# Adding the old recurrent states on VectorE in fp32 instead of by identity products in PSUM, with one staging tile for the attention output

## The chip, the cores and the metric

The kernel runs on one Trainium2 chip, on its eight cores, one batch row of the input each. The cores exchange nothing; each runs the same program on its own 4096 x 1024 slice. The metric is the device time of the slowest core in microseconds. A core has five engines that run side by side, each with its own queue in order: TensorE (PE, matrix products into PSUM), VectorE (DVE), ScalarE (ACT), GpSimd (POOL) and SyncE (SP), which here issues nearly all DMAs. They are held together by semaphores alone, written out by hand.

## The reference, cut to what matters

`x` is 8 x 4096 x 1024, there are 16 heads of width 64. After a layer norm, a gated recurrence over the 4096 tokens (the attention part) and a feed-forward net with ternary weights are added to `x`.

```python
xn = _layernorm(x)
q, k, v = proj(W_q), proj(W_k), proj(W_v)
aK, aC = sigmoid(proj(Wg_K, bg_K)), sigmoid(proj(Wg_C, bg_C))
def step(carry, inp):                      # one token, every head
    S_K, C_QV, G = carry                   # three 64 x 64 states, zero at the start
    S_K_gated = (aK_t[..., :, None] * aK_t[..., None, :]) * S_K
    C_QV_prev = aC_t[..., None] * C_QV
    k_t_C = einsum('bhk,bhkv->bhv', k_t, C_QV_prev)
    G    = aK_t[..., None] * G + k_t[..., :, None] * k_t_C[..., None, :]
    S_K  = S_K_gated + k_t[..., :, None] * k_t[..., None, :]
    C_QV = C_QV_prev + q_t[..., :, None] * v_t[..., None, :]
    S_C  = einsum('bhij,bhjv->bhiv', S_K, C_QV)
    o_t  = einsum('bhk,bhkv->bhv', q_t, S_C - G)
    return (S_K, C_QV, G), o_t
attn = outs @ W_o
ffn  = gelu(xn @ ternary(W1).T + b1) @ ternary(W2).T + b2   # FF = 4096
return x + attn + ffn
```

## The kernel before

The program has two parts with a barrier between them. Part A computes layer norm, projections, the recurrence and the attention output, and turns the feed-forward weights to ternary bf16 on the side. Part B is the feed-forward net. The change touches part A only.

**The recurrence in chunks.** The 4096 tokens are cut into 32 chunks of 128 (`c`), and the 16 heads into two groups of eight (`g`), which gives 64 half-chunks, `n = 2c + g`. Inside a chunk the recurrence is turned into products with causal masks; between chunks only the three states go on. They lie in SBUF in bf16 as `SCG`, 768 columns for each group: 256 for S_K, 256 for C_QV, 256 for G, with eight heads packed as two partition halves times four column blocks.

**One half-chunk is four steps on TensorE**, each answered by the other engines:
- `step_a` (L456, L467) forms two score blocks in `pU` and `pB`. DVE masks them into `U_sb` and `B_sb` (L756, two instructions each).
- `step_b` (L481, L490) adds the part that comes from the old S_K and the masked part in `pT`. DVE makes `F_sb` of it (L772).
- `step_c` (L501, L509, L517) makes a third block in `pU`, masked by DVE to `M_sb` (L756), and `pB`, copied by ACT to `Wn_sb` (L657, L658).
- `step_d` sums the output in `pT` (L527, L529, L541, L548; copied by ACT to `attn`, L664) and the new states in `pS` (S_K and C_QV, 512 columns) and in the upper half of `pB[0]` (G, 256 columns) by L563, L566 and L569. The old states go into the same sums as identity products: two of 512 columns (L534, one for each partition half) and two of 256 columns (L554). DVE then multiplies each sum by its decay into `SCG` (L788, L790, L792).

PE waits for `s_st` (the new `SCG`) ahead of L481 (of the half-chunk before the last) and ahead of L534 (of the last one), and for `s_Gst` (the sum of G has been read) ahead of L467.

**What lies between the steps.** After each of the eight steps of a chunk, PE runs pieces of dense work, in an order written out by hand in `gap_units`: gate projections (`g`), cumulated gates (`cum`), V (`v`), Q and K for two chunks at a time (`q`, `k`), a column sum (`col`) and the output projection (`wo`, L443). All share two PSUM banks `pD` in turn, so each piece waits until the piece two before it has been copied away by ACT. The gaps of even and odd chunks differ. The last chunk has only the `wo` pieces of chunk 30 left in its gaps.

**The side work.** In nine slots of every two chunks (`tern_slots`), a piece of the feed-forward weights is loaded to `wstage` by SP, and in the second half of them scaled and rounded on DVE (`to_int`, L798), shifted on ACT (`from_int`, L652), clipped on DVE (L804) and stored by SP. The engines' queues are in order, so an engine that waits in a slot holds what stands behind it.

**The attention output** `wo` of chunk `cc` is copied by ACT to `out_sb[cc % 2]` in two halves (L627) and stored by SP to `ypart` (L278), at a place in SP's queue that `sync_a` fixes: for odd `cc` in the following even chunk behind step 6, for even `cc` at the end of the following odd chunk. ACT waits for the store of two chunks earlier.

Of the kernel before, what the change touches and what calls it, by code (L numbers as in the profile page):

```python
# [80 lines left out]
def build(T=4096):  # L81
# [23 lines left out]
    with contextlib.ExitStack() as ctx:  # L105
# [24 lines left out]
                                              ("U", "B", "TF", "M", "W", "O", "ST")]  # L130
        s_Um, s_Bm, s_F, s_Mm, s_Gst, s_st = [sem("s_" + n) for n in
                                              ("Um", "Bm", "F", "Mm", "Gst", "st")]
        s_Wn, s_Oe = sem("s_Wn"), sem("s_Oe")
# [43 lines left out]
        with contextlib.ExitStack() as ctxA:  # L177
# [22 lines left out]
            Wn_sb = sbA("Wn_sb", [128, 2 * 256], BF16)  # L200
            SCG = sbA("SCG", [128, 2 * WCOLS], BF16)
            R_sb = sbA("R_sb", [128, 512], BF16)
            SS = [sbA("SS%d" % i, [128, 512], F32) for i in range(2)]
            EAst = [sbA("EAst%d" % i, [128, 8], F32) for i in range(2)]
            ERst = [sbA("ERst%d" % i, [128, 8], F32) for i in range(2)]
            attn = [sbA("attn%d" % i, [128, D], BF16) for i in range(2)]
            out_sb = [sbA("out_sb%d" % i, [128, D], BF16) for i in range(2)]
            wstage = [sbA("wstage%d" % i, [128, D], F32) for i in range(2)]
# [23 lines left out]
            def four(ap, n):  # L232
                return ap.rearrange("p (a n) -> p a n", n=n)
# [9 lines left out]
            def sync_a(e):  # L243
# [32 lines left out]
                def store_yp(cc):  # L276
                    e.wait_ge(s_ev, dense.ev[("wo", cc, 1)])
                    e.dma_start(dyp[L * cc:L * (cc + 1), :],  # L278
                                out_sb[cc % 2][:, :]).then_inc(q_yp[cc % 2], 16)

# [88 lines left out]
            def tensor_a(e):  # L369
# [152 lines left out]
                def step_d(c, g):  # L522
                    n = 2 * c + g
                    for i in range(4):
                        for q in range(2):
# [4 lines left out]
                                     stop=False, tile_position=(64 * q, 64 * q), skip_group_check=True)  # L530
                    if n > 0:
                        e.wait_ge(s_st, n)
                    for q in range(2):
                        e.matmul(pS[64 * q:64 * (q + 1), :], identb[:, 64 * q:64 * (q + 1)],  # L534
                                 SCG[:, WCOLS * g:WCOLS * g + 512], start=True, stop=False,
                                 tile_position=(0, 64 * q), skip_group_check=True)
                    e.wait_ge(s_Mm, n + 1)
# [14 lines left out]
                    mm.then_inc(s_O, 1)  # L552
                    for q in range(2):
                        e.matmul(pB[0][64 * q:64 * (q + 1), 256:512], identb[:, 64 * q:64 * (q + 1)],  # L554
                                 SCG[:, WCOLS * g + 512:WCOLS * g + 768], start=False, stop=False,
                                 tile_position=(0, 64 * q), skip_group_check=True)
                    e.wait_ge(q_zt[c % 2], 16 * (c // 2 + 1))
                    for i in range(4):
                        for q in range(2):
# [6 lines left out]
                            e.matmul(pS[64 * q:64 * (q + 1), 64 * i:64 * (i + 1)], kt, kt,  # L566
                                     start=False, stop=False,
                                     tile_position=(0, 64 * q), skip_group_check=True)
# [20 lines left out]
            def scalar_a(e):  # L589
                def evict(u):  # L590
# [24 lines left out]
                    elif kind == "cum":  # L615
                        g, h = u[2], u[3]
                        if g == 0 and h == 0 and cc > 0:
                            e.wait_ge(s_PR, cc)
                            e.wait_ge(s_R, cc)
                        e.activation((EA, ERKn[cc % 2])[g][:, 512 * h:512 * (h + 1)], src[:, :], AF.Exp,  # L620
                                     scale=-1.0)
                        e.activation((IAKp, IRZ)[g][cc % 2][:, 512 * h:512 * (h + 1)], src[:, :], AF.Exp,  # L622
                                     scale=1.0).then_inc(s_ev, 1)
                    else:
                        if u[2] == 0 and cc >= 2:
                            e.wait_ge(q_yp[cc % 2], 16 * (cc // 2))
                        e.activation(out_sb[cc % 2][:, 512 * u[2]:512 * (u[2] + 1)], src[:, :],  # L627
                                     AF.Copy).then_inc(s_ev, 1)
# [77 lines left out]
            def vector_a(e):  # L706
# [74 lines left out]
                def step_d(c, g):  # L781
                    n = 2 * c + g
                    at = WCOLS * g
                    ea = EAst[c % 2][:, 4 * g:4 * g + 4].unsqueeze(2).to_broadcast([128, 4, 64])
                    er = ERst[c % 2][:, 4 * g:4 * g + 4].unsqueeze(2).to_broadcast([128, 4, 64])
                    e.wait_ge(s_ss, c + 1)
                    e.wait_ge(s_ST, n + 1)
                    e.tensor_tensor(four(SCG[:, at + 512:at + 768], 64), four(pB[0][:, 256:512], 64),  # L788
                                    ea, ALU.mult).then_inc(s_Gst, 1)
                    e.tensor_tensor(SCG[:, at:at + 256], pS[:, 0:256],  # L790
                                    SS[c % 2][:, 256 * g:256 * (g + 1)], ALU.mult)
                    e.tensor_tensor(four(SCG[:, at + 256:at + 512], 64), four(pS[:, 256:512], 64),  # L792
                                    er, ALU.mult).then_inc(s_st, 1)
# [292 lines left out]
```

## Time and profile before

| | us |
|---|---|
| median of 3 runs (2139.72 to 2145.66) | 2140.71 |
| the profiled execution's own time | 2139.94 |
| its span on the slowest core (6) | 2138.4 |
| spans of the eight cores | 2129.2 to 2138.4 |

| core 6, stretch | PE busy | DVE busy | ACT busy | granted PE clock |
|---|---|---|---|---|
| 400 to 700 us (part A, chunks in steady order) | 274.92 of 300 | 169.70 | 178.52 | 0.99 |
| 1146 to 1164 us (last chunk) | 13.15 of 18 | 10.73 | 2.42 | 0.63 |
| 1174 to 1220 us (between the parts) | 0 of 46 | 0 | 0 | 0.50 |
| 1220 to 2138 us (part B) | 890.61 of 918 | 121.09 | 243.89 | 0.99 |

Busy times are of one engine in one stretch; a busy share says nothing alone about what a step waits for. The trace was taken in one execution, so its durations are set against that execution's own time. In the timeline rows "x8" means eight like instructions merged into one row, whose time is from the first start to the last end. "PE" times of matrix products run from the start of one to its modelled end, and neighbours overlap, so what an instruction costs is read from start to start.

### The profile page before, as it was taken

What the parts mean: (1) busy time and instruction counts of PE and PEld (TensorE: products, weight loads), DVE (VectorE), ACT (ScalarE), POOL (GpSimd) and SP (SyncE); (2) the same over time, 40 slices, a digit from 0 to 9 for tenths busy, and PEclk for the clock granted to TensorE, in tenths of its full rate; (3) what the DMA queues carried; (4) which work ended last, traced back from release to release, by engine and by line L of the source; (5) the groups of instructions that cost most, each with busy time, mean ns of one, the idle gap of its engine ahead of it and who ended that gap; (6) DMA issues with size and microseconds to landing.
All of it is one profiled execution on the core that took longest, in us unless ns stands there. A gap on an engine that the chain in (4) does not pass through costs nothing.

```text
span 2138.4 us, 46034 instructions; the slowest of 8 cores (2129.2 to 2138.4 us)
## 1 busy us (share of the span) xinstructions
PE 1915.2 (90%) x18208; PEld 1245.0 (58%) x18368; DVE 753.7 (35%) x1307; ACT 892.8 (42%) x1676; POOL 40.0 (2%) x43
## 2 busy tenths in 40 slices
PE   3699989999999989898997169999999999999999
PEld 1466546665556546565564146666666666666665
DVE  2154545555566656666654012111111111111010
ACT  3255665656655665656643022222222222222222
POOL 1000000000000000000000000000000000000000
PEclk9899999999999999999998589999999999999999
DMA  9954445444454556455511991111111111111100
GB/s 177 177 124 109 121 129 144 113 120 128 126 141 142 154 163 183 136 158 157 154 36 41 199 202 62 60 60 51 59 60 60 60 60 60 60 60 60 60 21 21
DMA packets 226056, 225.02 MB, mean 105 GB/s; under 512 B 170260, under 2 KB 170420, under 8 KB 225848
## 3 DMA queue, kind: packets, MB, share of 16 engines
q1 hardware_dynamic: 219464, 208.95, 35.9%
q0 software_dynamic: 6384, 13.11, 3.9%
q8 instruction: 153, 2.51, 0.5%
q14 instruction: 55, 0.45, 0.1%
HBM read 143.38 MB, written 50.33 MB: 91 GB/s over the span
## 4 chain that ended last, share of the span: by engine, by line
PE 77%; ACT 6%; SPq 5%; issue 4%; DMA 4%; DVE 3%; another core or an unknown queue 0%; ACTq 0%; DVEq 0%; POOL 0%; POOLq 0%
PE pD L420 11%; PE pD L991 10%; PE pD L401 10%; PE pU L977 10%; PE pB L977 10%; PE pT L991 5%; PE pS L991 5%; PE pD L443 4%; SPq L944 2%; SPq L941 2%; DMA wgc_sb<-wgc 2%; PE pD L429 2%; ACT spC L632 1%; ACT IAKp L622 1%; DMA wstage<-w 1%
## 5 line engine op out<-in xcount | busy, mean ns | idle before, releaser
L1003 ACT ACTIVATE h_fm<-pU,b_sb 128x256 bf16<-128x256 f32 x256 | 121.3, 474 | 538.8 <-PE pU L977 538.7
L977 PE MATMUL pU<-xnB_fm,W1T 128*128 128x256 bf16 x2048 | 246.2, 274 | 49.8 <-DMA W1T<-w1scr 49.8
L977 PEld LDWEIGHTS pU<-xnB_fm,W1T 128*128 128x128 bf16 x2048 | 201.0, 98 | 77.4 <-issue 50.2
L977 PE MATMUL pB<-xnB_fm,W1T 128*128 128x256 bf16 x2048 | 244.7, 273 | 0.0
L991 PE MATMUL pD<-W2T,h_fm 128*128 128x512 bf16 x1008 | 222.8, 379 | 0.8
L977 PEld LDWEIGHTS pB<-xnB_fm,W1T 128*128 128x128 bf16 x2048 | 200.6, 98 | 23.3
L991 PEld LDWEIGHTS pD<-W2T,h_fm 128*128 128x128 bf16 x1024 | 100.4, 98 | 120.7
L1003 ACT ACTIVATE h_fm<-pB,b_sb 128x256 bf16<-128x256 f32 x256 | 121.3, 474 | 102.4 <-PE pB L977 102.4
L1031 DVE TENSOR_TENSOR outB_sb<-pT,xB_sb 128x512 f32<-128x512 f32 x16 | 11.1, 691 | 356.8 <-PE pT L991 356.8
L613 ACT ACTIVATE e_scr<-pD 128x512 f32<-128x512 f32 x128 | 75.5, 596 | 136.1 <-PE pD L420 133.6
L991 PE MATMUL pT<-W2T,h_fm 128*128 128x512 bf16 x496 | 111.7, 384 | 21.7 <-DMA W2T<-w2scr 20.9
L420 PE MATMUL pD<-wv_sb,xn_fm 128*128 128x512 bf16 x464 | 118.7, 394 | 13.8 <-ACT IAKp L622 8.4
L420 PE MATMUL pD<-wgc_sb,xn_fm 128*128 128x512 bf16 x511 | 124.8, 388 | 5.0 <-issue 2.6
L401 PE MATMUL pD<-xn_fm,wq_sb 128*128 128x256 bf16 x1024 | 121.5, 275 | 3.6 <-ACT out_sb L627 0.9
L756 DVE TENSOR_TENSOR M_sb<-pU,consts_s 128x512 bf16<-128x512 f32 x128 | 82.5, 686 | 117.7 <-PE pU L501 117.7
L401 PE MATMUL pD<-xn_fm,wk_sb 128*128 128x256 bf16 x1024 | 118.8, 275 | 4.9 <-DMA wk_sb<-wk 4.9
L420 PE MATMUL pD<-wgk_sb,xn_fm 128*128 128x512 bf16 x511 | 122.2, 382 | 0.8
L443 PE MATMUL pD<-wo_sb,attn 128*128 128x512 bf16 x495 | 115.3, 381 | 3.2 <-DVE ERKn L744 2.2
L991 PE MATMUL pS<-W2T,h_fm 128*128 128x512 bf16 x496 | 112.3, 379 | 0.8
L401 PEld LDWEIGHTS pD<-xn_fm,wk_sb 128*128 128x128 bf16 x1024 | 98.5, 99 | 19.8 <-issue 5.2
L401 PEld LDWEIGHTS pD<-xn_fm,wq_sb 128*128 128x128 bf16 x1024 | 97.6, 99 | 18.3 <-issue 6.0
L1012 DVE TENSOR_TENSOR xB_sb<-xB_sb,yp_sb 128x1024 f32<-128x1024 f32 x32 | 39.1, 1222 | 195.5 <-DMA yp_sb<-ypart 195.5
(124 smaller groups left out, 2543.3 us busy)
## 6 DMA issues: line engine op xcount, KB each, us to landing
wstage<-w SPq DMA_DIRECT2D x128, 512.0 KB, 4.9
x_sb<-x SPq DMA_DIRECT2D x32, 512.0 KB, 4.7
xB_sb<-x SPq DMA_DIRECT2D x32, 512.0 KB, 4.5
y<-outB_sb SPq DMA_DIRECT2D x32, 512.0 KB, 3.0
xnpart<-xn_fm SPq DMA_DIRECT2D x16, 512.0 KB, 3.5
ypart<-out_sb SPq DMA_DIRECT2D x32, 256.0 KB, 3.0
w1scr<-wout SPq DMA_DIRECT2D x32, 256.0 KB, 4.9
w2scr<-wout SPq DMA_DIRECT2D x32, 256.0 KB, 4.6
```

Source lines behind the costliest of these rows:

```text
L401: mm = e.matmul(out[:, 256 * b:256 * (b + 1)], w[:, D * k + 128 * j:D * k + 128 * (j + 1)], xn_fm[cc % 2][:, 256 * k:256 * (k + 1)], start ...
L420: mm = e.matmul(out[:, :], xn_fm[(cc // 2) % 2][:, at:at + 128], W[n][:, D * k + 512 * h:D * k + 512 * (h + 1)], start=(kind == "v" and k ...
L429: mm = e.matmul(out[:, 128 * j:128 * (j + 1)], sp[g][:, 512 * h + 128 * j:512 * h + 128 * (j + 1)], maski, start=(j == 0), stop=(j == 3), ...
L443: mm = e.matmul(out[:, :], attn[cc % 2][:, 128 * k:128 * (k + 1)], W["wo"][:, D * k + 512 * h:D * k + 512 * (h + 1)], start=(k == 0), stop ...
L613: e.activation(e_scr[:, 512 * h:512 * (h + 1)], src[:, :], AF.Exp, scale=-1.0).then_inc(s_ev, 1)
L756: return e.tensor_tensor(four(dst, 128), four(src[:, :], 128), mask[:, None, :].to_broadcast([128, 4, 128]), ALU.mult)
L941: e.dma_start(W1T[:, FF * d_:FF * (d_ + 1)], dw1s[:, 128 * d_:128 * (d_ + 1)], transpose=True).then_inc(q_w1t, 16)
L944: e.dma_start(W2T[:, D * f_:D * (f_ + 1)], dw2s[:, 128 * f_:128 * (f_ + 1)], transpose=True).then_inc(q_w2t, 16)
L977: mm = e.matmul(out, W1T[:, FF * k + 128 * fc:FF * k + 128 * (fc + 1)], xnB[ti % 2][:, 256 * k:256 * (k + 1)], start=(k == 0), stop=(k == ...
L991: mm = e.matmul(f2_banks[r][:, :], h_fm[:, at:at + 128], W2T[:, D * fc + 512 * (r % 2):D * fc + 512 * (r % 2) + 512], start=(fc == 0), sto ...
L1003: e.activation(h_fm[:, 256 * fc:256 * (fc + 1)], f1_banks[fc % 4][:, 0:256], AF.Gelu, bias=b1_sb[:, fc:fc + 1]).then_inc(s_h, 1)
L1012: e.tensor_tensor(xc, xc, yp_sb[:, (cc % 2) * D:(cc % 2 + 1) * D], ALU.add).then_inc(s_half, 1)
```

## The change

In `step_d` PE no longer runs L534 and L554. The sums in `pS` start afresh (`start=(i == 0)` on the first product), and those in `pB[0]` go on without the old G. DVE adds the old states: two new instructions write `sumst`, a new fp32 tile of 768 columns, as PSUM plus `SCG` (256 columns for G, 512 for the other two). The three multiplications by the decays then read `sumst` in SBUF in place of PSUM. So DVE has five instructions where it had three. `s_Gst` is raised by the first addition, a new semaphore `s_SC` by the second, and `s_st` by the last multiplication as before. PE's wait for `s_st` ahead of L534 goes, and a wait for `s_SC` of the half-chunk before stands ahead of L563. DVE's wait for `s_ss` now comes behind the additions, and DVE waits for its own two additions ahead of the multiplications.

`out_sb` becomes one tile. ACT waits for the store of the chunk before, in place of the one two chunks before.

```diff
-            out_sb = [sbA("out_sb%d" % i, [128, D], BF16) for i in range(2)]
+            sumst = sbA("sumst", [128, WCOLS], F32)
+            out_sb = sbA("out_sb", [128, D], BF16)
@@ tensor_a, step_d
-                    if n > 0:
-                        e.wait_ge(s_st, n)
-                    for q in range(2):
-                        e.matmul(pS[64 * q:64 * (q + 1), :], identb[:, 64 * q:64 * (q + 1)],
-                                 SCG[:, WCOLS * g:WCOLS * g + 512], start=True, stop=False,
-                                 tile_position=(0, 64 * q), skip_group_check=True)
                     e.wait_ge(s_Mm, n + 1)
...
                     mm.then_inc(s_O, 1)
-                    for q in range(2):
-                        e.matmul(pB[0][64 * q:64 * (q + 1), 256:512], identb[:, 64 * q:64 * (q + 1)],
-                                 SCG[:, WCOLS * g + 512:WCOLS * g + 768], start=False, stop=False,
-                                 tile_position=(0, 64 * q), skip_group_check=True)
+                    if n > 0:
+                        e.wait_ge(s_SC, n)
                     e.wait_ge(q_zt[c % 2], 16 * (c // 2 + 1))
...
                             e.matmul(pS[64 * q:64 * (q + 1), 64 * i:64 * (i + 1)], kt, kt,
-                                     start=False, stop=False,
+                                     start=(i == 0), stop=False,
@@ scalar_a, evict of wo
-                        if u[2] == 0 and cc >= 2:
-                            e.wait_ge(q_yp[cc % 2], 16 * (cc // 2))
-                        e.activation(out_sb[cc % 2][:, 512 * u[2]:512 * (u[2] + 1)], src[:, :],
+                        if u[2] == 0 and cc >= 1:
+                            e.wait_ge(q_yp[(cc - 1) % 2], 16 * ((cc - 1) // 2 + 1))
+                        e.activation(out_sb[:, 512 * u[2]:512 * (u[2] + 1)], src[:, :],
@@ vector_a, step_d
-                    e.wait_ge(s_ss, c + 1)
                     e.wait_ge(s_ST, n + 1)
-                    e.tensor_tensor(four(SCG[:, at + 512:at + 768], 64), four(pB[0][:, 256:512], 64),
-                                    ea, ALU.mult).then_inc(s_Gst, 1)
-                    e.tensor_tensor(SCG[:, at:at + 256], pS[:, 0:256],
+                    e.tensor_tensor(sumst[:, 512:768], pB[0][:, 256:512], SCG[:, at + 512:at + 768],
+                                    ALU.add).then_inc(s_Gst, 1)
+                    e.tensor_tensor(sumst[:, 0:512], pS[:, :], SCG[:, at:at + 512],
+                                    ALU.add).then_inc(s_SC, 1)
+                    e.wait_ge(s_ss, c + 1)
+                    e.wait_ge(s_Gst, n + 1)
+                    e.tensor_tensor(four(SCG[:, at + 512:at + 768], 64), four(sumst[:, 512:768], 64),
+                                    ea, ALU.mult)
+                    e.wait_ge(s_SC, n + 1)
+                    e.tensor_tensor(SCG[:, at:at + 256], sumst[:, 0:256],
                                     SS[c % 2][:, 256 * g:256 * (g + 1)], ALU.mult)
-                    e.tensor_tensor(four(SCG[:, at + 256:at + 512], 64), four(pS[:, 256:512], 64),
+                    e.tensor_tensor(four(SCG[:, at + 256:at + 512], 64), four(sumst[:, 256:512], 64),
                                     er, ALU.mult).then_inc(s_st, 1)
```

## Rows read from the trace of the kernel before

**Rows 1.** Windows, part A: length, busy (x) by engine, PE clock, DMA share, GB/s.

```profile
400.00:700.00 300.00, 274.92 (x3266) 172.60 (x3296) 169.70 (x323) 178.52 (x328) 9.28 (x9) 0.99 0.50 134
```

**Rows 2.** Waits of PE, 160 to 1140 us: us in total, times, longest.

```profile
PE pD L429 <- ACT IAKp L622: 43.1, 29, 1.8
...
PE pD L429 <- ACT e_scr L613: 5.3, 6, 1.9
...
PE pD L443 <- DVE ERKn L744: 2.1, 13, 0.2
```

**Rows 3.** Timeline of PE in one step_d: start us, length us, instruction.

```profile
599.97 0.22 PE L529 MATMUL pT<-Xs,SCG 64*64 64x128 bf16 x2
600.12 0.41 PE L534 MATMUL pS<-SCG,consts_s 128*64 128x512 bf16 x2
600.36 0.39 PE L541 MATMUL pT<-M_sb,V_tm 128*64 128x128 bf16 x8
600.59 0.39 PE L548 MATMUL pT<-U_sb,Wn_sb 128*64 128x128 bf16 x8
600.81 0.28 PE L554 MATMUL pB<-SCG,consts_s 128*64 128x256 bf16 x2
600.92 0.20 PE L563 MATMUL pB<-Wn_sb,Kt 128*64 128x64 bf16 x2
```

**Rows 4.** One line's instructions, L534: min/median/max ns, first and last start.

```profile
L534 PE MATMUL pS<-SCG,consts_s x128: 403/403/637, 108.2 to 1164.1; 128*64 128x512 bf16 x128
```

**Rows 5.** Timeline of PE in the step_b that follows.

```profile
607.40 0.41 PE L481 MATMUL pT<-Xs,SCG 64*64 64x128 bf16 x8
607.74 0.41 PE L490 MATMUL pT<-U_sb,Kt 128*64 128x128 bf16 x8
```

**Rows 6.** Timeline of DVE from that step_d to the next F_sb.

```profile
601.59 0.42 DVE L788 TENSOR_TENSOR SCG<-pB,EAst 128x256 bf16<-128x256 f32 x1 [2.10 <-PE pS L569]
601.93 0.41 DVE L790 TENSOR_TENSOR SCG<-pS,SS 128x256 bf16<-128x256 f32 x1
...
602.93 0.75 DVE L798 TENSOR_SCALAR wstage<-wstage,colst 128x1024 f32<-128x1024 f32 x1
603.76 1.29 DVE L756 TENSOR_TENSOR U_sb<-pU,consts_s 128x512 bf16<-128x512 f32 x2
604.96 1.28 DVE L756 TENSOR_TENSOR B_sb<-pB,consts_s 128x512 bf16<-128x512 f32 x2
...
608.26 0.69 DVE L772 TENSOR_TENSOR F_sb<-pT,PR 128x512 bf16<-128x512 f32 x1 [0.52 <-PE pT L490]
```

**Rows 7.** Page, part 5: an fp32 addition out of SBUF on DVE.

```profile
L1012 DVE TENSOR_TENSOR xB_sb<-xB_sb,yp_sb 128x1024 f32<-128x1024 f32 x32 | 39.1, 1222 | 195.5 <-DMA yp_sb<-ypart 195.5
```

**Rows 8.** Timeline of ACT behind the same step_d.

```profile
603.90 1.14 ACT L652 ACTIVATE wout<-wstage,cbias 128x1024 bf16<-128x1024 f32 x1
605.87 0.60 ACT L604 ACTIVATE K_fm<-pD 128x512 bf16<-128x512 f32 x1 [0.83 <-PE pD L401]
```

**Rows 9.** Timeline in the last chunk: DVE, and PE where it waits.

```profile
1147.36 1.28 DVE L756 TENSOR_TENSOR U_sb<-pU,consts_s 128x512 bf16<-128x512 f32 x2
...
1148.78 0.53 PE L490 MATMUL pT<-U_sb,Kt 128*64 128x128 bf16 x6 [0.68 <-DVE U_sb L756]
```

**Rows 10.** Output staging: a late store on SP, and the next copy on ACT.

```profile
1051.42 0.32 SPq L278 DMA_DIRECT2D ypart<-out_sb  x1
...
1071.67 0.60 ACT L627 ACTIVATE out_sb<-pD 128x512 bf16<-128x512 f32 x1 [1.31 <-PE pD L443]
```

**Rows 11.** The same at the end of part A.

```profile
1168.05 0.32 SPq L278 DMA_DIRECT2D ypart<-out_sb  x1
...
1169.16 0.60 ACT L627 ACTIVATE out_sb<-pD 128x512 bf16<-128x512 f32 x1 [1.19 <-PE pD L443]
1170.84 0.60 ACT L627 ACTIVATE out_sb<-pD 128x512 bf16<-128x512 f32 x1 [1.07 <-PE pD L443]
```

**Rows 12.** Page, part 6: the store, KB each, median us to landing.

```profile
ypart<-out_sb SPq DMA_DIRECT2D x32, 256.0 KB, 3.0
```

More of the change, by code:

```diff
@@ L130, in build @@
                                               ("U", "B", "TF", "M", "W", "O", "ST")]
-        s_Um, s_Bm, s_F, s_Mm, s_Gst, s_st = [sem("s_" + n) for n in
-                                              ("Um", "Bm", "F", "Mm", "Gst", "st")]
+        s_Um, s_Bm, s_F, s_Mm, s_Gst, s_SC, s_st = [sem("s_" + n) for n in
+                                                    ("Um", "Bm", "F", "Mm", "Gst", "SC", "st")]
         s_Wn, s_Oe = sem("s_Wn"), sem("s_Oe")
@@ L278, in store_yp @@
                     e.dma_start(dyp[L * cc:L * (cc + 1), :],
-                                out_sb[cc % 2][:, :]).then_inc(q_yp[cc % 2], 16)
+                                out_sb[:, :]).then_inc(q_yp[cc % 2], 16)
                 def load_w(i):
@@ L785, in step_d @@
                     er = ERst[c % 2][:, 4 * g:4 * g + 4].unsqueeze(2).to_broadcast([128, 4, 64])
-                    e.wait_ge(s_ss, c + 1)
-                    e.wait_ge(s_ST, n + 1)
-                    e.tensor_tensor(four(SCG[:, at + 512:at + 768], 64), four(pB[0][:, 256:512], 64),
-                                    ea, ALU.mult).then_inc(s_Gst, 1)
-                    e.tensor_tensor(SCG[:, at:at + 256], pS[:, 0:256],
+                    e.wait_ge(s_ST, n + 1)
+                    e.tensor_tensor(sumst[:, 512:768], pB[0][:, 256:512], SCG[:, at + 512:at + 768],
+                                    ALU.add).then_inc(s_Gst, 1)
+                    e.tensor_tensor(sumst[:, 0:512], pS[:, :], SCG[:, at:at + 512],
+                                    ALU.add).then_inc(s_SC, 1)
+                    e.wait_ge(s_ss, c + 1)
+                    e.wait_ge(s_Gst, n + 1)
[3 more added lines that the diff above has]
+                    e.tensor_tensor(SCG[:, at:at + 256], sumst[:, 0:256],
                                     SS[c % 2][:, 256 * g:256 * (g + 1)], ALU.mult)
-                    e.tensor_tensor(four(SCG[:, at + 256:at + 512], 64), four(pS[:, 256:512], 64),
+                    e.tensor_tensor(four(SCG[:, at + 256:at + 512], 64), four(sumst[:, 256:512], 64),
                                     er, ALU.mult).then_inc(s_st, 1)
```

## The prediction

> **What bounds the kernel now.** I read the table of stretches first. From 400 to 700 us PE is busy 274.92 of 300 us at a granted clock of 0.99, DVE 169.70 and ACT 178.52 [rows 1]. The reader is to see that TensorE is nearly full in part A at the upper of its two clock levels, 2.4 GHz. So what leaves PE's queue there should shorten the time, unless a wait takes its place. The second view is PE's waits from 160 to 1140 us. The largest are for ACT (43.1 us ahead of L429, copies of `cum` pieces; 5.3 us for `e_scr`). For DVE there are only 2.1 us, in 13 waits of at most 0.2 [rows 2]. ACT's long wait lies inside a gap of dense work: the second `cum` piece waits for the copies of the first, which start when the first is done. It moves with PE and neither takes nor gives. The third view is the order in time of one `step_d` and what follows on PE, DVE and ACT, since averages don't say how early a mask is ready [rows 3, 5, 6, 8]. The last is the end of part A, where no dense work is left to cover anything [rows 9, 11].
>
> **PE, the products that go.** In [rows 3] L534 starts at 600.12 and L541 at 600.36: 0.24 us for the pair of 512-column products, though each row shows 0.41, as both halves run together. L554 starts at 600.81 and L563 at 600.92: 0.11 us. There are 128 L534, two in each of 64 half-chunks [rows 4], all but a few at the usual 403 ns. So 0.35 x 64 = 22.4 us.
>
> Is a part of this kept? L529 to L534 takes 0.15 us from start to start, where a pair of like products takes 0.05. One could hope that this bubble goes with the wait for `s_st`. But it stands as well between L481 and L490: the last L481 starts about 607.59 (607.40 + 0.41 less one product's 0.22), and L490 at 607.74, again 0.15 [rows 5]. Both are changes from 64x64 to 128x64 products. After the change L541 is that change, so the 0.15 stays and I count nothing for it. Does the new wait for `s_SC` cost PE anything? A satisfied wait can be priced: L541 to L548 has one between (for `s_Wn`) and takes 0.23, L548 to L554 has none and takes 0.22 [rows 3]. So 0.01 or nothing. The wait itself is for DVE's second addition of the half-chunk before, over 10 us earlier. Bounds for the PE term: if the bubble went too, 0.45 x 64 = 28.8; if the two waits at L563 showed a bubble like it, 0.11 less in each, 0.24 x 64 = 15.4. I take 22.4.
>
> The row comes first here: 0.24 and 0.11. The Trainium skill, "TensorE: Matmul & The Clock Gate", section "Back-to-back issue gap", gives N / 2.4 + 2.5 ns for a product of N columns at the upper clock. That would be 0.216 and 0.109 us, 20.8 us in all, 1.6 us less of a gain; it counts the stream alone, and the row holds what a start costs beside it.
>
> **DVE, five instructions for three.** An instruction of 256 columns lasts 0.42 us and the next starts 0.34 behind it; one of 512 lasts 0.69, and pairs of them are 1.20 apart, 0.60 each [rows 6]. The three old ones take 1.02 until the next can start, the five new ones 0.34 + 0.60 + 3 x 0.34 = 1.96. Added: 0.94 us. The trace has no fp32 product out of SBUF of this size. The nearest is L1012, 1222 ns for 1024 columns [rows 7], or 0.31 for 256, which would make the three multiplications 0.09 cheaper: 0.85 added. From above, if DVE's waits for itself take away all overlap and cost 0.1 each: 4 x 0.42 + 0.69 + 0.2 = 2.57, or 1.55 added. I take 0.94, since the multiplications have another instruction between them and the addition that each waits for.
>
> In [rows 6] the next instruction starts 0.08 us before the last one ends. The Trainium skill, "VectorE: DVE Perf Modes", section "The DRAIN you can't avoid", says that the next operation waits until the pipe is empty. By that the added time would be 0.42 + 0.69 = 1.11 us rather than 0.94, and the two places below would cost 2.2 us.
>
> What hides it? `s_Gst` is raised by the first of the five, a 256-column instruction as before, so L467 sees no change. `s_st` comes 0.94 later, but its reader is L481 two half-chunks on. What stands behind on DVE is the side work and the mask of the next `step_a`. In [rows 6] the side work ends at 603.68, the masks start at 603.76 and `U_sb` is ready at 605.05. It would be ready at 605.99, and L490 needs it at 607.74 [rows 5]: 2.69 us of room become 1.75. `B_sb` would end at 607.18, before `F_sb` can start at 608.26, ahead of which DVE idles 0.52. By then it has caught up. This is one of the tightest places, so in the steady part the 0.94 costs nothing; if the cover were gone it would be up to 60 us.
>
> Where there is no cover it counts in full. In the last chunk PE waits for `U_sb` (0.68 us) [rows 9], and L788 to `U_sb` to L490 is the path. This happens behind the half-chunks 61 and 62 (chunk 30 has no Q or K left to compute, chunk 31 no gates). 2 x 0.94 = +1.9 us, between 1.7 and 3.1.
>
> **ACT and the weight pieces.** DVE's `to_int` in the slot behind `step_d` ends at 603.68 and ACT starts `from_int` at 603.90, then idles 0.83 ahead of the next copy [rows 6, 8]. With 0.94 more, ACT starts about 604.6, and 0.7 of its 0.83 is used up. So it is just hidden here. But ACT stands in line for these pieces, and where a DMA is late as well, PE already pays: the 5.3 us ahead of L429 for `e_scr` [rows 2]. DVE later by 0.94 and PE earlier by 0.35 in each half-chunk make that more frequent. I take +1.0 us, between 0 and a doubling, +5.3.
>
> **One `out_sb`.** A store is issued at 1051.42, lands in some 3 us [rows 12], and the next copy into staging comes at 1071.67 [rows 10]. With one tile that copy waits for this very store: some 17 us of room. For the other parity the copy comes a whole chunk later. Only the end differs. The store of chunk 30 is issued at 1168.05, lands by 1171.05, and the two copies of chunk 31 start at 1169.16 and 1170.84 [rows 11]. The first would start at 1171.05 and the second 0.5 behind it, at 1171.54: +0.7 us on the last store. Bounds 0 to 2.
>
> **Sum.** -22.4 + 1.9 + 1.0 + 0.7 = -18.8 us. The profiled execution took 2139.9 (span 2138.4 and 1.5 around it), 0.8 below the median of 2140.7, so either may stand for it: 2139.9 - 18.8 = 2121.1. Part B is untouched and shifts as a whole, since its first weight loads start behind the last store.
>
> **Rivals.**
> - *PE's gain turns into waits for ACT* (no change). 22 us saved would reappear in the 43.1 us ahead of L429 [rows 2]. For it: ACT is busy 178.52 of 300 and its copies are in order. Against it: it idles beside PE (0.83 in rows 8), and the copies it is waited for start with the end of a PE piece. If all 22.4 come back as waits and the 3.6 us of the other terms stay: 2139.9 + 3.6 = 2143.5.
> - *Part of the gain is lost in the slots* (smaller gain). The weight chain takes 0.1 to 0.2 us out of each half-chunk, about 8 us in all: 2129.
> - *The slots decide* (slower). Nine slots in two chunks, three of them right behind `step_d`. If DVE's 0.94 goes through `to_int` to ACT and on to PE, 3 x 16 x 0.94 = 45 us against 22: 2140 + 45 - 19 = 2166. It decides from the point where ACT's room behind the slot (0.83 less the 0.7 used) is below nothing in most slots. Against it: the room is just enough, and PE's pieces are two deep in `pD`.
> - *The products cost what their rows say* (a larger gain): 0.41 + 0.28 = 0.69 in each half-chunk, 44 us, 2098. Against it: the starts in [rows 3].
>
> **How the numbers follow.** Forecast 0.76, smaller gain 0.12, larger gain 0.02, no change 0.05, slower 0.05. I call a difference of up to 0.3%, 6.4 us, no change. The first three are faster, 0.90; 0.05 and 0.05 remain. The likeliest case alone, with PE's term from 15.4 to 28.8 and the rest at its bounds, spans 2113 to 2132; its ends are unlikely together. With the smaller gain taken in, 2115 to 2130.
>
> **What would show it.** The rows of L534 and L554 gone; L529 to L541 0.15 us and L548 to L563 0.22 to 0.24 from start to start; five DVE rows behind each `step_d`, the masks 0.94 later and PE's waits for DVE from 160 to 1140 us still below 5 us; the 43.1 us ahead of L429 as before within 3; a wait of L627 for the store once, at the end. The prediction is wrong if PE's waits for ACT grow by 10 us or more, if `U_sb` or `M_sb` show among PE's waits in the steady part, or if the 0.35 us don't come out of the starts.

## The result and the profile after

| | before | after |
|---|---|---|
| median of 13 runs, us | 2140.77 | 2134.46 |
| span of the slowest core in the profiled execution | 2138.4 | 2130.4 |
| mean span of the eight cores | 2134.3 | 2123.7 |

The ratio of after to before is 0.9961, with a 95% interval of 0.995 to 0.9972. That is 8.3 us less, 6 to 11, where I had forecast 19. The direction is as forecast. The time lies outside my range of 2115 to 2130, and the gain is less than half of what I worked out. (The medians above hold a few executions in which one die ran at a lower clock; ratios here leave those out.)

The page of the kernel after, slowest core (4): busy time of each engine.

```profile
PE 1899.0 (89%) x17952; PEld 1233.5 (58%) x18112; DVE 809.3 (38%) x1435; ACT 895.6 (42%) x1676; POOL 40.5 (2%) x43
```

256 products are gone from PE and 128 instructions have come to DVE (1307 to 1435), 56 us more of its busy time. PE is busy 89% and not 90% of a shorter span. So it waits more than before.

Timeline of PE in one `step_d` after, as in [rows 3] before.

```profile
726.54 0.22 PE L530 MATMUL pT<-Xs,SCG 64*64 64x128 bf16 x2
726.69 0.41 PE L536 MATMUL pT<-M_sb,V_tm 128*64 128x128 bf16 x8
726.94 0.39 PE L543 MATMUL pT<-U_sb,Wn_sb 128*64 128x128 bf16 x8
727.16 0.20 PE L556 MATMUL pB<-Wn_sb,Kt 128*64 128x64 bf16 x2
```

L530 to L536 is 0.15 us, so the bubble of the change from 64x64 to 128x64 products stayed. L543 to L556 is 0.22, as long as L548 to L554 was without a wait, so the new wait costs nothing. From the first product here to the last quoted one it is 0.62 us, where the same stretch of [rows 3], L529 to L563, was 0.95.

What a step costs shows only over many. I took the start of each of the four steps from the trace on all eight cores and averaged the time to the next step, by the place of the half-chunk in its two chunks (k counts these pairs of chunks, so 4k and 4k+1 are the even chunk, 4k+2 and 4k+3 the odd one). The "first half" is half-chunks 4 to 31, in which weight pieces are summed (the first rounding comes in half-chunk 29), and the "second half" is 32 to 59, in which they are rounded. Two chunks, with their sixteen steps, are called a period. The steps that moved most, in us (no other by more than 0.07):

| step of half-chunk | before, first / second half | after, first / second half |
|---|---|---|
| `step_d`, 4k+1 | 3.692 / 3.693 | 3.368 / 3.368 |
| `step_d`, 4k+2 | 5.832 / 5.832 | 5.506 / 5.506 |
| `step_d`, 4k+3 | 3.673 / 3.673 | 3.348 / 3.348 |
| `step_d`, 4k | 4.387 / 4.397 | 4.278 / 4.353 |
| `step_a`, 4k+3 | 4.664 / 4.557 | 4.641 / 5.006 |
| `step_b`, 4k+3 | 4.896 / 4.768 | 4.929 / 4.826 |
| all sixteen (two chunks) | 68.37 / 68.12 | 67.21 / 67.54 |

Three of four `step_d` give 0.325 us. The fourth gives 0.11 or 0.04. And in the second half `step_a` of 4k+3 takes back 0.45. Rows show what both places look like. First the even chunk (`step_d` of 4k), on ACT from its copy of `IAKp` at 308.80, then on PE.

```profile
308.80 0.59 ACT L615 ACTIVATE IAKp<-pD 128x512 bf16<-128x512 f32 x1
309.28 1.06 ACT L638 ACTIVATE wstage<-wstage 128x1024 f32<-128x1024 f32 x1
310.23 0.20 ACT L638 ACTIVATION_READ_ACCUMULATOR wstage<-wstage 128x1 f32 x1
310.32 0.60 ACT L657 ACTIVATE attn<-pT 128x512 bf16<-128x512 f32 x1
310.80 0.61 ACT L613 ACTIVATE ERKn<-pD 128x512 bf16<-128x512 f32 x1
311.27 0.62 ACT L615 ACTIVATE IRZ<-pD 128x512 bf16<-128x512 f32 x1
...
312.14 0.38 PE L430 MATMUL pD<-consts_s,spC 128*128 128x128 bf16 x4 [0.36 <-ACT IRZ L615]
```

No row of ACT has idle time in front. The weight slot (L638, 309.28 to 310.43) pushes `attn` and both `cum` copies back, and PE's second `cum` piece waits 0.36 us for `IRZ`. PE's saving of 0.33 has become this wait: averaged over the cores, PE waits for `IRZ` 4.5 us in half-chunks 4 to 59, where it was 0.7 before.

Now the odd chunk behind the `step_d` quoted above (core 4). Timeline of DVE, to be held against [rows 6], then the rows of SP and ACT, and PE where it waits.

```profile
727.84 0.42 DVE L780 TENSOR_TENSOR sumst<-pB,SCG 128x256 f32<-128x256 f32 x1 [1.45 <-PE pS L562]
728.18 0.68 DVE L782 TENSOR_TENSOR sumst<-pS,SCG 128x512 f32<-128x512 f32 x1
728.78 0.41 DVE L786 TENSOR_TENSOR SCG<-sumst,EAst 128x256 bf16<-128x256 f32 x1
...
729.78 0.42 DVE L803 TENSOR_SCALAR wout<-wout 128x1024 bf16<-128x1024 bf16 x1
730.12 0.74 DVE L797 TENSOR_SCALAR wstage<-wstage,colst 128x1024 f32<-128x1024 f32 x1
730.78 1.28 DVE L749 TENSOR_TENSOR U_sb<-pU,consts_s 128x512 bf16<-128x512 f32 x2
731.98 1.27 DVE L749 TENSOR_TENSOR B_sb<-pB,consts_s 128x512 bf16<-128x512 f32 x2
733.17 0.68 DVE L703 BATCH_NORM_STATS2 lnst<-x_sb 128x6 f32<-128x512 f32 x1
733.77 0.67 DVE L704 BATCH_NORM_STATS2 lnst<-x_sb 128x6 f32<-128x512 f32 x1
734.55 0.21 DVE L706 BATCH_NORM_AGGREGATE lnkeep<-lnst 128x2 f32<-128x12 f32 x1
734.72 0.69 DVE L765 TENSOR_TENSOR F_sb<-pT,PR 128x512 bf16<-128x512 f32 x1
735.62 0.81 DVE L715 TENSOR_SCALAR xn_tm<-x_sb,lnkeep 128x1024 bf16<-128x1024 f32 x1 [0.21 <-ACT lnkeep L633]
...
736.88 1.24 SPq L255 DMA_TRANSPOSE xn_fm<-xn_tm  x1
738.23 0.50 SPq L248 DMA_DIRECT2D x_sb<-x  x1
738.83 0.39 SPq L287 DMA_DIRECT2D wstage<-w  x1
...
745.12 0.75 DVE L797 TENSOR_SCALAR wstage<-wstage,colst 128x1024 f32<-128x1024 f32 x1 [3.56 <-DMA wstage<-w]
...
746.02 1.15 ACT L645 ACTIVATE wout<-wstage,cbias 128x1024 bf16<-128x1024 f32 x1 [2.66 <-DVE wstage L797]
...
750.12 0.38 PE L430 MATMUL pD<-consts_s,spK 128*128 128x128 bf16 x4 [1.39 <-ACT e_scr L606]
```

The three multiplications out of SBUF take 0.41 or 0.42 us and start 0.33 apart, as those out of PSUM did, and the clip (L803) at 729.78 starts 1.94 behind the first addition, where it started 1.00 behind the first multiplication before. So 0.94 more was right. But between `B_sb` and `F_sb` DVE works on the statistics of the next `x`, and the 0.52 us of idle time ahead of `F_sb` [rows 6] is gone. The aggregate is late, so ACT's `lnkeep` and the norm (L715) are too: from DVE's first instruction that reads PE's sums to the norm it is 7.78 us, and in the same place before it was 7.28 (601.59 to 608.87). SP turns the normed chunk first and issues the load of the next weight piece behind it, at 738.83. DVE waits 3.56 us for that piece, ACT 2.66 for DVE's rounding, and PE 1.39 for a copy that ACT makes late.

This chain is not new. Rows of the same place in the kernel before, core 6:

```profile
602.59 0.42 DVE L804 TENSOR_SCALAR wout<-wout 128x1024 bf16<-128x1024 bf16 x1
608.87 0.81 DVE L722 TENSOR_SCALAR xn_tm<-x_sb,lnkeep 128x1024 bf16<-128x1024 f32 x1
611.77 0.39 SPq L286 DMA_DIRECT2D wstage<-w  x1
618.44 0.75 DVE L798 TENSOR_SCALAR wstage<-wstage,colst 128x1024 f32<-128x1024 f32 x1 [3.13 <-DMA wstage<-w]
620.56 1.15 ACT L652 ACTIVATE wout<-wstage,cbias 128x1024 bf16<-128x1024 f32 x1 [3.45 <-DMA w1scr<-wout]
624.66 0.38 PE L429 MATMUL pD<-consts_s,spK 128*128 128x128 bf16 x4 [1.85 <-ACT e_scr L613]
```

Here PE waits even longer, 1.85 us, and ACT's own wait ends with the landing of a store. So one place can't show the loss; only the count can. Of the 56 `step_a` of 4k+3 in the second half (seven on each of eight cores), 23 lasted over 4.6 us before and 37 after. The rounding of the piece for `step_c` starts 6.33 us into that step on average, where it was 5.84.

The rest of the difference is in what the metric takes. Up to the first transposing DMA of part B (called the time to part B below) the eight cores are 11.8 us earlier on average. From there to the end they take 965.3 us in place of 964.1. And the slowest core is 6.7 us behind the mean in place of 4.1. 11.8 - 1.2 - 2.6 = 8.0 us, which is the difference of the two spans. The 2.6 may be chance: in the executions on record the slowest core is 4.3 to 12.8 us behind the mean with the change, and 2.6 to 19.1 without it.

### The profile page after: what moved, and what is told of

Read it like the earlier page. It is cut to its first block, busy times and chain, and to the rows that moved or that the text cites. A ratio compares the mean times of both kernels' runs of the same rounds, so it can differ in the third digit from the quotient of the medians.

```text
span 2130.4 us, 45779 instructions; the slowest of 8 cores (2112.8 to 2130.4 us)
## 1 busy us (share of the span) xinstructions
PE 1899.0 (89%) x17952; PEld 1233.5 (58%) x18112; DVE 809.3 (38%) x1435; ACT 895.6 (42%) x1676; POOL 40.5 (2%) x43
## 4 chain that ended last, share of the span: by engine, by line
PE 77%; ACT 7%; SPq 5%; issue 5%; DMA 4%; DVE 2%; another core or an unknown queue 0%; ACTq 0%; DVEq 0%; POOL 0%; POOLq 0%
PE pD L421 11%; PE pD L990 10%; PE pB L976 10%; PE pU L976 10%; PE pD L402 9%; PE pT L990 5%; PE pS L990 5%; PE pD L444 5%; SPq L943 2%; SPq L940 2%; DMA wgc_sb<-wgc 2%; PE pD L430 1%; DMA wstage<-w 1%; ACT IAKp L615 1%; ACT spC L625 1%
```

## The experiments

Each kernel was timed against the kernel before on its own chip and time, so the ratios compare, and medians of different batches don't. Step means are over the eight cores of the profiled execution, as in the table above. The 56 values behind a mean of `step_a` of 4k+3 scatter, so that the mean has a standard error of about 0.08 us in the kernel before and 0.12 in the changed one.

**The staging tile alone**, on the kernel before.

```diff
-            out_sb = [sbA("out_sb%d" % i, [128, D], BF16) for i in range(2)]
+            out_sb = sbA("out_sb", [128, D], BF16)
-                        if u[2] == 0 and cc >= 2:
-                            e.wait_ge(q_yp[cc % 2], 16 * (cc // 2))
+                        if u[2] == 0 and cc >= 1:
+                            e.wait_ge(q_yp[(cc - 1) % 2], 16 * ((cc - 1) // 2 + 1))
```

> The kernel before with the single output staging tile alone; PE's identity products and DVE's three multiplications stay. Theory (the staging tile costs only at the end): +0.3 to +0.7 us against before, about 2141, no wait of L627's kind for a store in the steady part. Rival (the single tile takes part of the gain): 2143 or more, and ACT's output copies wait for DMA in the chunks.

Ratio 0.9985 (0.9974 to 0.9995), median 2141.57. The period means are 68.31 and 68.14, as before. From `step_a` of half-chunk 61 to part B it is 39.50 us, before 39.51. The single tile costs nothing, not even the 0.7 us that I had charged. `step_d` of 4k is 4.320 and 4.385 here, so part of what this step gained in the changed kernel (4.278 and 4.353 from 4.387 and 4.397) is there without any change on PE.

**PE's part alone.** Nothing adds the old states in this kernel.

```diff
 # the changed kernel, vector_a step_d: the three multiplications of before
-                    e.tensor_tensor(sumst[:, 512:768], pB[0][:, 256:512], SCG[:, at + 512:at + 768], ALU.add)
-                    e.tensor_tensor(sumst[:, 0:512], pS[:, :], SCG[:, at:at + 512], ALU.add)
+                    # L788, L790, L792 of the kernel before, out of PSUM
 # tensor_a: wait for s_st in place of s_SC
```

> The change without VectorE's additions: the identity products are gone and nothing adds the old states in their place, so each half-chunk's states hold only its own part; three multiplications out of PSUM as before. Theory (the loss lies in two places: ACT is full beside step_d of the first half of even chunks, which PE's 0.32 us can't shorten; and DVE's later rounding of weight pieces holds ACT, then PE, in step_a of the second half of odd chunks in the second half of part A): step_d of half-chunks 4k still saves only 0.0 to 0.1 us of 0.32, but step_a of half-chunks 4k+3 in the second half of part A is back at 4.56 us mean (5.01 in the changed kernel); total 4 to 6 us below the changed kernel, 2126 to 2129. Rival (DVE's additions cost nothing in the steady part; the loss is all on PE and ACT): the mean of step_a 4k+3 stays near 5.0 and the total within 2 us of the changed kernel.

Ratio 0.9925 (0.9896 to 0.9953). `step_a` of 4k+3 in the second half fell to 4.637 us from 5.006, and `step_d` of 4k stayed at 4.305 and 4.391. So the loss in `step_a` of 4k+3 needs DVE's additions, and the one in `step_d` of 4k has nothing to do with them. Mean time to part B: 16.5 us less than before.

**DVE's part alone.** The old states are in the sums twice.

```diff
 # the kernel before with one out_sb; vector_a step_d: the five instructions of after
+            sumst = sbA("sumst", [128, WCOLS], F32)
+                    e.tensor_tensor(sumst[:, 512:768], pB[0][:, 256:512], SCG[:, at + 512:at + 768], ALU.add)
+                    e.tensor_tensor(sumst[:, 0:512], pS[:, :], SCG[:, at:at + 512], ALU.add)
 # the multiplications read sumst
```

> The kernel before with the single staging tile and with VectorE's five instructions, PE's identity products kept (the old state is so counted twice in the sums). Theory: PE's step_d as before, step_a of half-chunks 4k+3 in the second half of part A longer by 0.3 to 0.5 us than in before, 1.9 us at the last chunk; total +4 to +7 us against before, 2145 to 2148. Rival (DVE's extra 0.94 us is hidden): +2 to +3 us, 2143.

Ratio 1.0005 (0.9985 to 1.0025). `step_a` of 4k+3 is 4.640 in the second half against 4.557, and the mean time to part B is 3.0 us more, most of it the last chunk. Here I was wrong and the rival was nearer. The load for `step_c` is issued as late here as in the changed kernel (0.64 us into the step), and DVE's rounding is late too: ACT waits for it 18.9 us on core 4, 20.1 in the changed kernel, 6.9 before. Yet PE hardly pays. Neither half alone makes the 0.45 us; both together do. The 0.08 us that each shows alone is within the scatter. Waits of ACT for DVE's rounding in the two kernels, this one first.

```profile
ACT wout L654 <- DVE wstage L806: 18.9, 17, 2.6
```

```profile
ACT wout L645 <- DVE wstage L797: 20.1, 17, 3.1
```

**The rounding ahead of the multiplications.** My first account put the loss on the two or three slots right behind `step_d`.

```diff
                         tern(c, s)
+                        if s % 4 == 3:
+                            mults(c, s // 4)     # the three multiplications, cut out of step_d
```

> The changed kernel with the three multiplications moved behind DVE's side work of the same step, so that the rounding of a weight piece starts 0.94 us behind the sums, about as in the kernel before (1.02). Theory (the delay of the rounding is what costs): step_a of half-chunks 4k+3 in the second half of part A back to about 4.6 us from 5.01, ACT's waits for DVE's rounding back from 16 to 20 us to 4 to 7, total 3 to 5 us below the changed kernel, 2128 to 2130. Rival (DVE's total load, not its order, costs): unchanged within 1.5 us.

Ratio 0.9959 (0.9942 to 0.9976), as the changed kernel's, and `step_a` of 4k+3 is 5.143. The rounding behind `step_d` of 4k+1 did start 3.0 us into the step (4.0 in the changed kernel, 3.4 before), and nothing came of it. That account fell and the rival held. I then compared, slot by slot, when the load of each piece is issued. One stands out, that of `step_c` in odd chunks. DVE waits for it in 56 of 56 cases, as it did in 54 of 56 before, but it is issued 0.6 us into the step in the changed kernel and here, and 0.07 before and 0.12 in the kernel with PE's part alone. It stands behind the transposing DMA in SP's queue, and this edit leaves the norm as late as it was.

**The multiplications behind the next `step_b`.**

```diff
+                        if s % 4 == 1 and 2 * c + s // 4 > 0:
+                            mults(*divmod(2 * c + s // 4 - 1, 2))
```

> The changed kernel with the three multiplications moved behind DVE's work of the next step_b (the new state is read two half-chunks on). Between the sums and the next F_sb DVE then has 0.94 us of additions where the kernel before had 1.02 us of multiplications. Theory (DVE's extra 0.94 us makes F_sb and the norm behind it in step_b of odd chunks late by 0.5 us; SP, in order, waits for that norm and issues the load of the next weight piece late; the piece's rounding, ACT's queue and then PE follow): the rounding in the slot of step_b of odd chunks starts again 2.5 us into the step (3.04 in the changed kernel), the load of the next slot is issued at 0.1 us into step_c (0.61), step_a of half-chunks 4k+3 in the second half of part A falls to about 4.6 us from 5.0, the last chunk gives 2 us back; total 2126 to 2129 against 2134 for the changed kernel. Rival (the moved work only changes the place of the delay; the loss comes from PE being 0.33 us faster against a DMA latency): 4.9 or more in that step, total above 2131.

The load is issued at 0.10 us, the rounding in `step_b` of odd chunks starts at 2.53 us, and `step_a` of 4k+3 is 4.606. All as the theory had it, in the steps. In time the verdict is weak: 0.9956 (0.9917 to 0.9995), with runs from 2124 to 2147, not told apart from the changed kernel's 0.9961. In the profiled execution cores 0 and 1 had a granted clock of 0.955; cores 4 to 7, at about 0.97, took 2119.2 us on average, and in the changed kernel 2122.8.

**SP's order.**

```diff
                     for s in range(8):
+                        if c % 2 == 1 and s in (1, 3) and (c, s) in tern_at:
+                            after_tern(left)       # weight load and store
+                            left = tern_at[(c, s)]
...
                             if s in (1, 3) and c + 3 + s // 2 < CH:
                                 turn_xn(c + 3 + s // 2)
```

> The changed kernel, in SP's queue alone: in step_b and step_d of the first half of odd chunks (where SP turns the normed chunk and loads the next x) the weight pieces' load and store are issued ahead of these, not behind. Theory (the load of the piece for step_c is late because it stands behind the transposing DMA, which waits for DVE's norm): DVE no longer waits for that load in step_c of odd chunks (it does in 56 of 56 cases now), its rounding starts near 2.5 us into the step in place of 6.3, and step_a of half-chunks 4k+3 falls from 5.0 to 4.4 us or below in the second half of part A; total 5 to 8 us below the changed kernel, 2126 to 2129. Rival (the stall comes from ACT's copies, not from the load): step_a of 4k+3 stays within 0.1 us of 5.0.

Ratio 0.9927 (0.9896 to 0.9958). `step_a` of 4k+3 is 4.325 in the second half, with 4 of 56 over 4.6 us, and the period mean there 67.0 in place of 67.54. Its timeline on core 4, SP and then DVE, where the load is issued at 728.17 and the rounding at 737.39 has no wait in front.

```profile
728.17 0.33 SPq L287 DMA_DIRECT2D wstage<-w  x1
732.79 0.33 SPq L291 DMA_DIRECT2D w1scr<-wout  x1
733.29 1.30 SPq L255 DMA_TRANSPOSE xn_fm<-xn_tm  x1
...
737.07 0.40 DVE L806 TENSOR_SCALAR wout<-wout 128x1024 bf16<-128x1024 bf16 x1
737.39 0.75 DVE L800 TENSOR_SCALAR wstage<-wstage,colst 128x1024 f32<-128x1024 f32 x1
```

The rounding came back to 3.54 us into `step_c`, not 2.5 as expected, since the norm and the statistics stand ahead of it on DVE; from 6.33 that is still enough. The edit moves the store of a piece as well as the load. ACT's shift (`from_int`) in this step waited in 52 of 56 cases in the changed kernel, 35 times last for the rounding and 17 times for the landing of a store; now it waits in none. What the load and the store each bring isn't shown.

**The slot of even chunks moved to `step_b` of the second half.**

```diff
-    where = [(c, s) for c in range(CH) for s in ((1, 2, 6, 7), (1, 2, 3, 5, 7))[c % 2]]
+    where = [(c, s) for c in range(CH) for s in ((1, 5, 6, 7), (1, 2, 3, 5, 7))[c % 2]]
```

> The changed kernel with the weight slot of step_c in even chunks moved to step_b of their second half. Theory (with a weight piece behind step_c of even chunks ACT is busy without a break until the cumulated gates of step_d are copied, so PE's 0.33 us there become a wait): step_d of half-chunks 4k falls from 4.28 to about 3.8 us in both halves of part A, 15 x 0.5 = 7 us off the changed kernel's part A, total about 2127. Rival (that step is bound by PE and the copies alone, whatever the slot): step_d of 4k stays at 4.2 to 4.4, total within 2 us of the changed kernel.

`step_d` of 4k fell to 3.873 and 3.963 us from 4.278 and 4.353: ACT's slot is what holds it. But the kernel is slower, 1.0063 (1.0026 to 1.01). With three slots in a row `step_a` of 4k+3 rose to 6.272 and of 4k+2 to 4.968 in the second half. DVE waited for the load in 88% of the slots in step 6 of even chunks, where it never had. The gain at one place was lost where the slots wait for their DMAs.

**All three edits.**

> The three edits together: multiplications behind the next step_b, weight load and store ahead of the transposing DMA, the slot of step_c in even chunks moved. Theory: the gains add up but for what step_a of 4k+3 can only get back once: about 2116 to 2120. Rival (DMA latency binds them all): 2126 or more, not below the best of the three alone by more than 2 us.

Ratio 0.9967 (0.9938 to 0.9996); the slots in a row kept their price (period means 67.32 and 68.09). The rival held.

**Two edits: multiplications behind `step_b`, SP's order.**

> The changed kernel with two edits, slots as they were: the multiplications behind the next step_b, and the weight load and store ahead of the transposing DMA in odd chunks. Theory (both shorten the one path norm, SP, load, rounding, ACT, PE; the second cuts it, the first also takes 1.9 us out of the last chunk): step_a of half-chunks 4k+3 at 4.3 us in the second half of part A as with the second edit alone, last chunk 2 us shorter, spans of undisturbed cores 2 us below that kernel's; total 2121 to 2128. Rival (late DMAs come up elsewhere): total not below the second edit alone, 2130 or more.

Ratio 0.9911 (0.9892 to 0.9931). Period means 66.69 and 66.78 us, and the mean time to part B is 21.5 us less than before. Waits of PE on core 4 from 160 to 1130 us; the changed kernel's four largest first.

```profile
PE pD L430 <- ACT IAKp L615: 40.7, 27, 1.8
PE pD L436 <- ACT V_tm L600: 9.5, 14, 0.7
PE pD L430 <- ACT e_scr L606: 8.6, 6, 1.9
PE pD L421 <- ACT IAKp L615: 7.3, 14, 0.6
```

```profile
PE pD L433 <- ACT IAKp L618: 43.1, 29, 1.8
PE pD L439 <- ACT V_tm L603: 9.9, 14, 0.7
PE pD L424 <- ACT IAKp L618: 4.4, 14, 0.3
PE pD L433 <- ACT IRZ L618: 4.3, 12, 0.4
```

On the same core the kernel before had:

```profile
PE pD L429 <- ACT e_scr L613: 5.3, 6, 2.0
PE pD L429 <- ACT IRZ L622: 0.6, 2, 0.3
```

The long waits for `e_scr` are gone. The 4.3 us for `IRZ`, the even chunk's share, are left; they are in the changed kernel too (4.3 us in 12 waits).

**The same with the slot in `step_a` of the second half, (1, 4, 6, 7).**

> As the last kernel, with the weight slot of step_c in even chunks moved to step_a of their second half, where the slots behind it are two steps away. Theory (ACT is full beside step_d of half-chunks 4k only because of that slot; the loss of the moved slot before came from three slots in a row waiting for each other's DMAs): step_d of 4k at about 3.85 us, with no new wait in step_a of 4k+2 or 4k+3; period mean 66.4 us in both halves, total 2114 to 2122. Rival (any other place of the slot costs as much as it gives): period mean 66.9 or more.

Ratio 0.99 (0.9887 to 0.9913), median 2120.35, runs from 2118.63 to 2123.49: the best of all, though its interval overlaps the last kernel's. `step_d` of 4k is 3.880 and 3.989. But the period means are 66.80 and 66.92, and the rival is right on that. `step_a` of 4k+1 takes 4.549 in place of 4.33 to 4.37, and `step_b` of 4k+3 0.15 to 0.21 more. Of the 0.4 us that ACT gives back at one place about all goes at the others. What the move brings beyond the two edits isn't shown.

**SP's order on the kernel before.**

> The kernel before with SP's order alone edited (weight load and store ahead of the transposing DMA). Theory (the DMA path costs the kernel before a little in the same place): step_a of half-chunks 4k+3 from 4.56 to about 4.3 us in the second half of part A and step_b 4.77 to 4.7, total 2 to 5 us below before, 2136 to 2139, so that most of what the same edit gives the changed kernel (0.7 us a period in step_a) is the change's own loss. Rival (the edit helps both kernels alike, and the change was not the cause): 0.6 us a period or more here too.

Ratio 0.9984 (0.9975 to 0.9993). `step_a` of 4k+3 falls by 0.30 in the second half, and none of the 56 lasts over 4.6 us, but `step_b` of 4k+3 and `step_d` of 4k take most of it (0.13 and 0.07), and the period means are 68.27 and 68.05 against 68.37 and 68.12. The edit gives the kernel before 0.1 us a period, and gave the changed kernel 0.55 in the second half. So about half a microsecond of what it mends there is the change's own loss. With this queue order on both sides, part A differs by 20.7 us (1169.4 to 1148.7, mean time to part B; the second has the multiplications moved as well), close to the 18.8 forecast. That closeness is partly luck: 0.42 us a period in the first half comes from `step_b` of 4k+3 (5.094 to 4.676), which the forecast had no term for, and `step_d` of 4k gives only 0.10 and 0.13 where it counted 0.35.

## Why the prediction was wrong, point by point

- **PE, 22.4 us.** The mechanism on PE held: bubble kept, waits free. The size was 0.325 us in three half-chunks of four. My 0.35 was the sum of two readings to the hundredth, and what I had put down to the start of a product beside its stream isn't in the step means. By the Trainium skill, "TensorE: Matmul & The Clock Gate", section "Back-to-back issue gap", an estimate for the two is 0.216 + 0.109 = 0.325 us; the step means (0.324 to 0.326) agree, and it was the better price. That is 1.6 us of the 22.4. The step that failed is that I let all 64 count. In the sixteen half-chunks 4k ACT has no room, and at most 0.08 us of 0.325 was saved (the staging tile alone shows 0.04 of it). That is 4 us. I had read one `step_d` of the other kind, and had judged ACT by its 60% busy share and an idle time of 0.83 us in one place.
- **DVE, five instructions.** 0.94 us more, to the hundredth. From half-chunk 61 to part B it is 1.5 us more with PE's saving inside it, and 2.4 with DVE's part alone; I had 1.9. The cover is where I failed. I wrote that DVE has caught up ahead of `F_sb`, where it idled 0.52 us. But 0.94 is more than 0.52. I took `B_sb`'s end for the end of DVE's work, when three statistics rows stood between in the part of the view that I had left out. I checked PE's need for `F_sb` and not what stands behind `F_sb` on DVE: the norm, and behind it SP's queue.
- **ACT and the weight pieces, +1.0 us.** The right chain with the wrong entrance and size. It is entered by the late norm and SP's order, not by the slot behind `step_d`; that was shown by moving each (no effect for the slot, then 0.4 and 0.7 us in `step_a` of 4k+3). It cost about 0.5 us a period in the second half, some 3.5 us where I had charged 1.0. I had 5.3 as its upper bound.
- **The staging tile, +0.7 us.** Nothing. ACT waited once for the store at the end, as forecast (2.42 us), but the last two stores are issued 3.51 us apart, and were 3.45 apart before.
- **How the misses add up.** Of the 10.5 us between 18.8 and 8.3, my estimate from the step means puts 1.6 on the price of the products, 4 on `step_d` of 4k and 2.5 on the weight chain. The rest, 2 to 3 us, is no larger than what part B and the slowest core vary by.
- **The range.** I added up its upper end wrongly. With PE's term at 15.4 and the others at their upper bounds it is 2139.9 - 15.4 + 3.1 + 5.3 + 2.0 = 2134.9, not 2132, so the likeliest case alone reached the measured 2134.5. (The case of products at the length of their rows comes to 2099, not 2098.)
- **My signs of being wrong.** None of them came. PE's waits for ACT grew by 5 us averaged over the cores (63 to 68 in half-chunks 4 to 59), under the 10 that I had named; `U_sb` and `M_sb` show only in half-chunk 1 and from 61 on, outside the steady part; and the starts gave their 0.33. A limit of 10 us was too wide for a gain of 19.
- **The rivals.** "Part of the gain is lost in the slots" was the case that came, with 2129 against 2132 to 2134. I gave it 0.12. It was not 0.1 to 0.2 us out of each half-chunk, as I had it, but two kinds of place. I held it for unlikely since each place that I looked at had some room; none was looked at with PE faster and DVE slower at once.
- **What stays open.** The 1.2 us that part B takes more. It varied from 963.0 to 967.0 us over the kernels without an edit there, so it may be chance. Why PE's and DVE's shares cost together and not alone (0.08 each in `step_a`, 0.45 together; with the `step_b` behind it 0.19, 0.04 and 0.51) would fit a chain whose room is used up by their sum. That is argued: no run varied one of them in small steps.

## What to carry to other kernels

Work taken off a full engine is saved only where the engine that it next waits for has room at that place; so check each kind of place in the schedule, not one, and look for rows without idle time on the neighbour. When instructions are added to an engine that has idle time, follow what stands behind them in its queue until the first idle time that is longer than what was added, then every other in-order queue that waits for something on the way. Here the one that mattered issued DMAs, and moving a load and a store ahead of a wait that they do not need gave 0.55 us a period where about 0.5 had been lost. And a stall seen in one place of the profile after the change is held against the same place before, and counted, before it is called the cause.

## What the hardware showed that I had not expected

An fp32 `tensor_tensor` of 256 columns out of SBUF lasted 0.41 to 0.42 us and let the next start 0.33 us later, the same as out of PSUM, and the waits for DVE's own additions, with one instruction in between, cost nothing (1.94 us for five instructions). On PE a satisfied wait, one or two in a row, cost at most 0.01 us between products of the same tiling (L543 to L556 0.22 us with two, L548 to L554 0.22 with none before). In `step_c` of odd chunks DVE waited for a 512 KB load in 54 of 56 cases before and 56 of 56 after, as long as the load was issued behind the transposing DMA; issued ahead of it, in none.
